# Projection between the two tiles of Q and K, and the residual addition ahead of the second parts of Q and K

## The diff under test

On TensorE, in the units with `norm_at(u)[1] < H // 2`, the projection of unit u is issued between the first and the second tile of Q and K of unit u + 3, and no longer behind both. The order of the ring D follows. On VectorE, the residual addition of these units stands ahead of both second parts, and no longer behind them.

```diff
@@ d_order
         if u + 3 < NU:
-            d_order += qk_jobs(u + 3)
+            d_order += qk_jobs(u + 3)[0:1]
         if u == NU - 1:
             d_order += y_jobs(0)
         if u < NU and norm_at(u)[1] < H // 2:
             d_order += [("proj", u)]
+        if u + 3 < NU:
+            d_order += qk_jobs(u + 3)[1:2]
@@ VectorE
+                if u < NU and norm_at(u)[1] < H // 2:
+                    residual(u)
                 if u + 3 < 2 * B:
                     second_parts(u + 3)
-                if u < NU and norm_at(u)[1] < H // 2:
-                    residual(u)
@@ TensorE
-            def qk_of(u, idle=0):
+            def qk_of(u, idle=0, which=(0, 1)):
...
-                for j, (lo, hi) in enumerate(QKJ[L]):
+                for j in which:
+                    lo, hi = QKJ[L][j]
...
                 if u + 3 < NU:
-                    qk_of(u + 3, idle["qk"])
+                    qk_of(u + 3, idle["qk"], (0,))
                 if u < NU and norm_at(u)[1] < H // 2:
                     projection(u, idle["proj"])
+                if u + 3 < NU:
+                    qk_of(u + 3, 0, (1,))
```

## The computation

```python
h = _modulate(_layernorm(x), shift_msa, scale_msa)
qkv = (h @ w_qkv + b_qkv)
attn = softmax(einsum('bhqd,bhkd->bhqk', q, k) * hd ** -0.5)
o = einsum('bhqk,bhkd->bhqd', attn, v)
x = x + g_msa * (o @ w_proj + b_proj)          # the projection and the residual addition
xn = _modulate(_ln(x), sh_mlp, sc_mlp)
x = x + g_mlp * mlp(xn)                        # one expert in L0 and L2, four in L1
...
U, _ = jnp.linalg.qr(P)
x_rot = x + einsum('btd,nd->btn', z_rot - z, U)
```

## Baseline

| | |
|---|---|
| time, median of 3 | 667.68 us (666.88 to 668.91) |
| the profiled execution | 666.27 us, span 664.6 us |
| TensorE busy (matmul) | 517.5 us, 78% |
| VectorE busy | 450.8 us, 68% |
| ScalarE busy | 318.8 us, 48% |
| GpSimd busy | 274.7 us, 41% |
| chain that ended last | TensorE 35%, VectorE 28%, GpSimd 15%, issue 12% |
| mean granted TensorE clock | 0.854 |

### One profiled run, no edit

One profiled execution on the slowest core, in us unless ns is written; L12 is line 12 of the kernel. 1 busy time (PEld: TensorE's weight loads), 2 busy tenths in 40 slices (PEclk: granted clock), 3 DMA queues, 4 the chain that ended last, 5 costly groups with the idle time before them and its releaser, 6 DMA issues.

```text
span 664.6 us, 12253 instructions
## 1 busy us (share of the span) xinstructions
PE 517.5 (78%) x4078; PEld 343.9 (52%) x4078; DVE 450.8 (68%) x1410; ACT 318.8 (48%) x454; POOL 274.7 (41%) x659
## 2 busy tenths in 40 slices
PE   2535968866868868689968987997889777888887
PEld 0311425544545545466746754674666556555654
DVE  7465688878888788775566675667676656647452
ACT  1212533624625427347745945783677264363521
POOL 6210156666656666663423542344155333110200
PEclk9755557869878789798997997999799788899998
DMA  6530621610201102011000110020002001100000
GB/s 195 161 86 1 196 75 47 202 57 19 63 15 36 48 0 75 8 37 46 1 1 1 39 44 1 0 76 8 1 1 82 1 1 39 44 1 2 1 10 28
DMA packets 47520, 29.12 MB, mean 44 GB/s; under 512 B 6036, under 2 KB 45534, under 8 KB 47332
## 3 DMA queue, kind: packets, MB, share of 16 engines
q1 hardware_dynamic: 46486, 27.90, 14.7%
q10 hardware_dynamic: 972, 0.44, 0.3%
HBM read 22.28 MB, written 5.94 MB: 42 GB/s over the span
## 4 chain that ended last, share of the span: by engine, by line
PE 35%; DVE 28%; POOL 15%; issue 12%; ACT 4%; DMA 2%; SPq 2%; ACTq 1%; POOLq 0%; DVEq 0%
PE A L1968 8%; PE D L1991 7%; PE D L1639 4%; DVE nm L1220 3%; DVE vb L1422 3%; DVE xh L1154 3%; DVE Pt L1285 3%; DVE sc L1230 3%; POOL qsc L811 3%; POOL qsc L816 2%; PE D L1755 2%; PE O L1795 2%; PE A L1973 2%; POOL rstd L763 2%; DVE cut L1105 2%
## 5 line engine op out<-in xcount | busy, mean ns | idle before, releaser
L1015 ACT ACTIVATE PT<-A 128x1024 f32<-128x1024 f32 x96 | 98.1, 1022 | 71.6 <-PE A L1781 70.9
L1639 PE MATMUL D<-ident 128*128 128x128 f32 x600 | 99.8, 326 | 26.8 <-DVE nm L1220 18.9
L1639 PEld LDWEIGHTS D<-ident 128*128 128x128 f32 x600 | 88.8, 231 | 40.5 <-DVE nm L1220 21.9
L941 ACT CAST sc<-D 128x512 bf16<-128x512 f32 x96 | 55.7, 584 | 84.7 <-PE D L1755 84.7
L809 POOL TENSOR_SCALAR qsc<-vb 64x1 f32<-64x1 f32 x64 | 19.3, 302 | 165.0 <-DVE vb L1422 165.0
L1968 PE MATMUL A<-h2T,W 128*128 128x256 f32 (+1 forms) x240 | 80.7, 429 | 0.4
L1220 DVE TENSOR_REDUCE nm<-D 128x2 bf16<-128x512 f32 x96 | 66.3, 690 | 18.6 <-PE D L1755 17.7
L1755 PE MATMUL D<-KS,QS 54*128 54x256 bf16 x384 | 42.5, 301 | 36.3 <-DVE nm L1220 31.3
L1795 PE MATMUL O<-PT,V 128*32 128x256 f32 x768 | 59.4, 429 | 1.0 <-ACT PT L1015 0.5
L763 POOL TENSOR_TENSOR rstd<-ve,mhalf 128x2 f32<-128x2 f32 x24 | 16.9, 703 | 79.6 <-DVE ve L1146 79.6
L1968 PEld LDWEIGHTS A<-h2T,W 128*128 128x128 f32 (+1 forms) x240 | 37.9, 200 | 19.6 <-issue 13.3
(11 more groups left out here) (279 smaller groups left out, 1023.3 us busy)
## 6 DMA issues: line engine op xcount, KB each, us to landing
parts_scratch<-parts SPq DMA_DIRECT2D x36, 144.0 KB
QS<-parts_scratch SPq DMA_DIRECT2D x144, 36.0 KB
KS<-parts_scratch SPq DMA_DIRECT2D x132, 36.0 KB
W<-in_L_cond_w_dram SPq DMA_DIRECT2D x10, 288.0 KB
gates<-gates_scratch SPq DMA_DIRECT2D x3, 576.0 KB, 5.7
W<-in_L_cond_W_dram SPq DMA_DIRECT2D x1, 1134.0 KB
WF<-in_L_cond_w_dram SPq DMA_DIRECT2D x5, 216.0 KB
x<-in_x_dram SPq DMA_DIRECT2D x4, 144.0 KB, 3.7
```

The costliest lines, as they stand in the source:

```text
L941: release(nc.scalar.copy(sc[:, h // 2, :, :], D(name)[:, :].rearrange("p (n k) -> p n k", n=NT)), name)
L1015: release(nc.scalar.activation(PT[:, n % NPT, :, :], A(name)[:, :, :], ACT.Exp, scale=SCALE), name)
L1639: mm(into, ident[:, :], ident[:, :], start=True, stop=True)
```

## Forecast, written ahead of the run

VectorE was taken to set the pace, from the residual addition through the normalisation. Unit losses of 3 x 1.05 + 2 x 0.8 = 4.7 us, taken as 4.3 us in all, gave 671.9 us, range 669.4 to 673.6 us.

## On the chip

The edit cost 0.65% of the run time.

The kernel took 671.44 us (median of 19 runs, 665.86 to 677.20) against 666.89 us of the kernel before (19 runs, 660.79 to 669.72). The ratio is 1.0065 with a 95% interval of 1.0033 to 1.0096, that is 2.2 to 6.4 us slower. The comparison leaves disturbed runs out; the medians and the spread include them. The profiled execution took 673.20 us, against 666.27 us of the one before.

What follows compares the result with a forecast made beforehand.

Steps and rivals of the forecast that it cites:

- What bounds the place: Ends of units 0 to 4: VectorE sets the pace from residual addition through normalisation; nearly all of 4.7 us is carried.
- the larger unit 5: Unit 5, after the touched units: may absorb some of the 4.7 us delay; 4.3 us was taken in all.
- The size of each unit's loss: Ends of units 0 to 4: moments 1.0 to 1.1 us later in 1, 3, 4; net 0.8 us in 0, 2.
- The 0.2 us gained by the addition in units 0 and 2: VectorE, units 0 and 2: addition gains about 0.2 us, no longer behind second parts, then pays 1.02 us.
- lost filler of TensorE's wait for oT: TensorE, ends of touched units: second Q and K tile, about 0.55 us, leaves the wait, delaying next unit's weights off-chain.
- The 4.3 us forecast: Whole kernel: total slowdown taken as 4.3 us, from a 4.7 us sum over the ends of units 0 to 4.
- The strongest way to the other side: VectorE: addition's 0.2 us gain counts, second parts enter the deviation wait, later waits absorb them; 666.8 us, no separate chance.

## Afterwards

### Why the prediction was right, and where it was not

**Main cause.** The kernel became slower by 2.2 to 6.4 us (671.44 against 666.89 us, ratio 1.0065) because VectorE now makes the second parts of Q and K, 1.02 us, between the residual addition and the moments, in five units, and no longer while it waits for the projection. With TensorE's new order kept and only the two second parts put elsewhere (one ahead of the addition, one behind the moments), the kernel took 665.62 us, 0.9994 of the kernel before (0.9966 to 1.0022). Under TensorE's old order, with the second parts behind the addition, it took 1.0035 of it (1.0004 to 1.0066), and with each of them made twice in that place 1.0123 (1.0079 to 1.0167). With TensorE's new order and the addition left behind both second parts it took 1.0148 (1.0105 to 1.0192), as the addition then waits for the tile behind the projection.

**What bounds the place: right.** The prediction said that the path goes from the residual addition over the moments, GpSimd's deviation and the normalisation, and that nearly all of a delay there would be carried. In the change's trace the moments start 0.80, 3.18, 3.93 and 5.99 us later than before in units 0 to 3, and the next unit's oT ends 0.81, 3.25, 3.97 and 6.78 us later: nothing is made good in between. The prediction let 0.4 us of 4.7 us be taken up by the larger unit 5; with each second part made twice, unit ends 9.0 us longer in sum cost 8.2 us (5.3 to 11.1 us), so whether some of it is taken up stays open. The Trainium skill, page "Perfetto Trace Analysis", section Optimization Strategy, says to find the gaps on the engine of interest and what blocks it there, and that engines may differ by regime. Here that is where the loss shows: VectorE's busy time fell from 450.8 to 449.6 us, while its gap ahead of the addition in unit 1 grew from 0.31 to 2.47 us, ended by the projection.

**The size of each unit's loss: a little too high.** The prediction had 1.0 to 1.1 us for units 1, 3 and 4 and 0.8 us for units 0 and 2, 4.7 us in all. Where the projection ran at the full clock after the change, it was 0.89 us (unit 4) and 0.68 us (units 0 and 2), 4.0 us in all with 0.89 us for units 1 and 3 too. The second parts and the gaps around them put 0.81 us, not 1.02 us, between addition and moments (1.30 us in unit 4 against 0.49 us before, from the addition to the moments: the pieces' rows overlap, and the addition's own end overlaps the first of them), and the addition itself came 0.08 us later after oT at the full clock (1.43 against 1.35 us). The 0.2 us gained by the addition in units 0 and 2 came out at 0.16 us, but the prediction took for a trait of these units what came from the clock in one trace. In the trace before, the clock was at 0.50 in their tiles of Q and K, the second tile ended late, and the projection and the second parts waited for it. With the second parts behind the addition under TensorE's old order, the clock was full in unit 0, TensorE had done both tiles and stood 1.30 us ahead of the projection, and there was nothing to gain: the addition came 1.42 us after oT, against 1.35 us in units 1, 3 and 4 of the kernel before.

**TensorE's clock: missed.** The prediction named the second tile of Q and K as lost filler of TensorE's wait for oT, put that loss off the chain, and had no term for the clock. In the profiled execution the projections of units 1 and 3 took 2.26 and 1.92 us instead of 1.22 us, at a granted clock of 0.50 and 0.59, and the addition waits for their end (2.47 us in unit 1): those two ends were 1.48 and 1.13 us longer than the same end at the full clock. Nothing shows that such falls are a lasting part of the change. This execution had the lowest mean granted clock of 19, 0.843; the mean over the 19 is 0.866, as over 29 executions of the kernel before. The 4.3 us forecast and the 4.3 us by the ratio (0.0065 x 666.89) agree partly by chance: the interval of 2.2 to 6.4 us holds 4.0 us without a clock term as well as more with one. Such a fall isn't new with the change either: before it, the clock was at 0.50 in the tiles of Q and K of units 0 and 2, but had risen to 1.00 and 0.99 by the projection, and those ends were only 0.21 us longer than the others. The Trainium skill, page "TensorE: Matmul & The Clock Gate", section The HAM clock gate, says that the array runs at either 1.2 or 2.4 GHz by how busy it was lately and that the place of the switch differs from run to run of one kernel. The rows agree on the two levels, 0.50 and 1.00. On the second, each trace here is of another kernel; of one kernel only the mean over an execution is on record, and it went from 0.843 to 0.891 in the 19 executions of the change.

**What stays open.** How much of the measured loss is a lasting part of TensorE's new order. With the second parts behind the addition and TensorE's old order the kernel was 1.0035 of before (1.0004 to 1.0066), with the whole change 1.0065 (1.0033 to 1.0096), and with the empty wait filled by idle products in two units 1.0055 (1.0017 to 1.0093). These intervals overlap. The middles of the first two lie 2.0 us apart (0.0030 x 666.89); a cost of that size by TensorE's order, if VectorE lays the second parts behind the addition, is neither shown nor excluded. When VectorE doesn't, none was measured.

**The strongest way to the other side**, second parts taken up by the wait for GpSimd's deviation, couldn't happen in the order that was written: that wait starts behind the moments, and the second parts stood ahead of them. It stayed 0.82 us long as before. Once one piece did stand behind the moments, the wait was 0.44 to 0.49 us, and the time was 665.62 us, with no price of the piece to be seen.

### What to carry to other kernels

Before moving an operation forward on an in-order engine, look at what stood in its wait: work that was free there is paid in full when it lands behind the operation that ended the wait, if the path to the end goes on from that operation. Here an addition that came at most 0.16 us earlier cost 0.7 to 0.9 us a unit at the full clock. Take pieces that nobody needs soon out of the stretch between a result and its next reader, and put them in a wait on either side; and when a filler of TensorE's wait is moved, check the granted clock of what follows it.

### What the runs showed of the hardware

The clock's fall at the ends of the units was larger and more changeable than expected. A projection of 8 products took 1.22 us at a granted clock of 1.00 and 2.26 us at 0.50, and the units whose projection ran below 1.00 differ between the traces: none in the kernel before, units 1 and 3 with the change, 1 and 2 with the second parts around the addition and the moments, 2 with the wait filled. In one end (unit 3 of the change) the clock was at 1.00 while TensorE stood (1.79 us idle ahead of the projection) and then fell in the projection; with one second part ahead of the addition and one behind the moments, and again with the addition behind both, the same gap in unit 3 (1.79 us too) had no fall behind it and the projection took 1.22 us. A fall that began ahead of the projection cost about the same in either order of TensorE in unit 1: 4.19 us from oT to the moments with both tiles first, 4.21 us with one tile first, against 2.7 us at the full clock.
